# Two heads' weight products taken out of the round loop and put between the maxima of the second cross attention

### Which function is being tuned?

```python
x = _layernorm(x + _L0_attn_ref(x, ...))            # prefix linear attention
x = _layernorm(x + _L0_xattn_ref(x, ctx_512, ...))  # causal cross attention
x = _layernorm(x + _L0_ffn_ref(x, W1, W2))
x = _layernorm(x + _L1_attn_ref(x, ...))            # "a1": 32 heads, rotary, quantised weights
x = _layernorm(x + _L1_xattn_ref(x, ctx_512, ...))  # fifth block
x = _layernorm(x + _L1_ffn_ref(x, ...))

# the fifth block: 16 heads over 1444 keys of width 64, softmax over all keys
q_hk = (hidden_q @ Wq.T).reshape(b, s, H, K)
q_big = jnp.einsum('bshk,hkq->bshq', q_hk, w_kc_q)
kv_rope = kv_c * cos[None] + _rotate_half(kv_c) * sin[None]
q_r = jnp.einsum('bshq,hqr->bhsr', q_big, W_qr)
k_r = jnp.einsum('bld,hdr->bhlr', kv_rope, W_kr)
attn = jax.nn.softmax(jnp.einsum('bhsr,bhlr->bhsl', q_r, k_r), axis=-1)
ctx_c = jnp.einsum('bhsl,bld->bhsd', attn, kv_rope)
ctx_lat = jnp.einsum('bhsd,hkd->bshk', ctx_c, w_kc_kv)
out = ctx_lat.reshape(b, s, H * K) @ Wo.T
```

### Which lines change?

Heads 14 and 15 (thirds 42 to 47) leave the front. The remaining 42 thirds are spread over the same points. Third 42 now stands ahead of the first unit's queries, 43 after the layer norms, 44 to 47 behind the maxima 0 to 3. The fillers behind the queries are halved (8 matmuls to 4), and those behind each of the six maxima (4 to 2). Bank 3 is kept from the work items until third 47, so the first maximum goes to banks 4 and 5 in place of 3 and 4; the first user of bank 3, and the shift row, wait for head 15's store.

```diff
-        PREPARE = {prep_points[n * len(prep_points) // (3 * HX)]: n for n in range(3 * HX)}
-        assert len(PREPARE) == 3 * HX
+
+        PREP_EARLY = 3 * (HX - 2)
+        PREPARE = {prep_points[n * len(prep_points) // PREP_EARLY]: n for n in range(PREP_EARLY)}
+        assert len(PREPARE) == PREP_EARLY
...
-        FILL_TURN, FILL_QUERY, FILL_MAX, FILL_ROW, FILL_CHUNK = 4, 4, 2, 4, 4
+        FILL_TURN, FILL_QUERY, FILL_MAX, FILL_ROW, FILL_CHUNK = 4, 2, 1, 4, 4
...
-            return ends[:1] + [("turn", 0, 0)] + late + [("query", 0, 0)] + ends[1:] \
-                + maxima_of(0, 0, MAXIMA) + [("row", 0, 0), ("query", 1, 0)] \
-                + [("chunk", 0, 0), ("chunk", 1, 0)]
+            prep = [("prep", n, 0) for n in range(PREP_EARLY, 3 * HX)]
+            items = ends[:1] + [("turn", 0, 0)] + late + prep[:1] + [("query", 0, 0)] + ends[1:] + prep[1:2]
+            for k in range(MAXIMA):
+                items += maxima_of(0, k, k + 1) + prep[2 + k:3 + k]
+            return items + [("row", 0, 0), ("query", 1, 0)] + [("chunk", 0, 0), ("chunk", 1, 0)]
...
+        prepared = ITEMS.index(("prep", 3 * HX - 1, 0))
+        HEAD_BANK = 3
...
-                free = [b for b in WORK if b != held and (at > switch or b not in LATE_BANKS)]
+                free = [b for b in WORK if b != held and (at > switch or b not in LATE_BANKS) and (at > prepared or b != HEAD_BANK)]
...
+                if HEAD_BANK in first_use[item]:
+                    pe.wait_ge(sem("head_stored"), HX)
...
+                    if what == "prep":
+                        prepare_head(i)
                     if what == "row" and i == 0:
+                        pe.wait_ge(sem("head_stored"), HX)
                         fill(FILL_ROW)
...
-            pe.wait_ge(sem("head_stored"), HX)
+            pe.wait_ge(sem("head_stored"), HX - 2)
             walk(ITEMS)
...
+                    elif what == "prep":
+                        prepare_head(i)
```

### What did one profiled run look like?

How to read it: one execution, slowest core, us unless ns; L and a number is a source line. 1 busy time by engine, 2 the same in 40 slices (tenths; PEclk the granted TensorE clock), 3 DMA queues, 4 the chain that set the end, 5 groups by cost and what they waited for, 6 DMA issues and landing times.

```text
span 550.8 us, 10074 instructions; the slowest of 8 cores (542.1 to 550.8 us)
## 1 busy us (share of the span) xinstructions
PE 497.5 (90%) x3854; PEld 361.0 (66%) x3854; DVE 337.3 (61%) x634; ACT 230.0 (42%) x631; POOL 266.5 (48%) x251
## 2 busy tenths in 40 slices
PE   4989888997989999889998989989889989799896
PEld 3856567876767677756665558655658756565585
DVE  0476767468336667776777755577566697485233
ACT  1623433125235565315564533365243455445200
POOL 8144511233484320117897836377383577298401
PEclk9999989999779999999999999999989999999999
DMA  7940000012112222700000000000000000000000
GB/s 229 280 121 1 2 1 1 0 35 68 35 33 69 68 68 71 261 1 0 1 2 2 0 1 1 1 9 1 1 1 0 2 8 1 1 1 1 2 1 15
DMA packets 13010, 19.27 MB, mean 35 GB/s; under 512 B 2367, under 2 KB 9232, under 8 KB 12834
## 3 DMA queue, kind: packets, MB, share of 16 engines
q1 hardware_dynamic: 12962, 18.62, 11.2%
HBM read 18.20 MB, written 0.41 MB: 34 GB/s over the span
## 4 chain that ended last, share of the span: by engine, by line
PE 69%; DVE 14%; ACT 9%; issue 5%; DMA 1%; POOL 1%; SPq 0%; POOLq 0%; ACTq 0%; DVEq 0%
PE psum L598 65%; DVE pmax L1384 3%; PE psum L687 2%; ACT prob_ring L965 2%; ACT probsT L965 1%; DVE drec L1394 1%; ACT hid L965 1%; DMA a_bo<-in_L_attn_bo 1%; DVE xf_tok L1176 1%; ACT q_hl L965 1%; PE psum L636 1%; PE psum L777 1%; ACT reluq L965 0%; DVE stat L1168 0%; DVE kblock L1331 0%
## 5 line engine op out<-in xcount | busy, mean ns | idle before, releaser
L965 ACT ACTIVATE prob_ring<-psum 120x400 f32<-120x400 f32 (+2 forms) x224 | 101.3, 467 | 156.8 <-PE psum L598 151.8
L1529 POOL TENSOR_TENSOR scores<-scores,prob_ring 120x800 f32<-120x800 f32 x63 | 119.3, 1894 | 24.5 <-ACT prob_ring L965 19.2
L1384 DVE TENSOR_REDUCE pmax<-psum 100x2 f32<-100x960 f32 (+1 forms) x96 | 107.1, 1155 | 22.7 <-PE psum L598 22.2
L598 PE MATMUL psum<-prob_ring,ctx_tok 120*64 120x200 f32 (+1 forms) x768 | 76.7, 342 | 0.0
L598 PE MATMUL psum<-q_hl,hid 128*120 128x400 f16 (+1 forms) x192 | 67.7, 352 | 5.6 <-ACT prob_ring L965 2.8
L598 PEld LDWEIGHTS psum<-prob_ring,ctx_tok 120*64 120x64 f32 (+1 forms) x768 | 51.5, 138 | 21.6 <-issue 9.9
L598 PE MATMUL psum<-hid,q_hl 128*100 128x480 f16 (+1 forms) x192 | 55.4, 370 | 9.9 <-DVE pmax L1384 6.0
L598 PEld LDWEIGHTS psum<-q_hl,hid 128*120 128x120 f16 (+1 forms) x192 | 25.3, 132 | 39.4 <-ACT prob_ring L965 20.2
L598 PE MATMUL psum<-q_hm,kblock 65*121 65x400 f16 (+1 forms) x144 | 48.1, 334 | 0.0
L1452 POOL TENSOR_TENSOR kblock<-expq,rows_sb 128x400 f16<-128x400 f16 x32 | 26.5, 852 | 40.6 <-PE psum L598 28.2
L1529 POOL TENSOR_TENSOR scores<-prob_ring 121x800 f32<-121x800 f32 x16 | 30.1, 1884 | 32.7 <-ACT prob_ring L965 32.2
(11 more groups left out here) (186 smaller groups left out, 907.6 us busy)
## 6 DMA issues: line engine op xcount, KB each, us to landing
prob_ring<-in_head_w SPq DMA_DIRECT2D x16, 288.0 KB, 2.7
f_W<-in_L_ffn_W SPq DMA_DIRECT2D x2, 1024.0 KB, 11.3
prob_ring<-in_head_w SPq DMA_DIRECT2D x16, 96.0 KB, 2.7
ctx_tok<-in_ctx SPq DMA_DIRECT2D x4, 360.0 KB
a_weights<-in_a_weights SPq DMA_DIRECT2D x1, 1024.0 KB
prob_ring<-in_head_w SPq DMA_DIRECT2D x16, 64.0 KB, 2.7
f_W<-in_L_ffn_w_gate SPq DMA_DIRECT2D x1, 1024.0 KB, 5.9
a_weights<-in_L_ffn_w_up SPq DMA_DIRECT2D x1, 1024.0 KB, 8.0
```

The source lines that it names most:

```text
L598: return nc.tensor.matmul(out, lhsT, rhs, start=start, stop=stop)
L965: return nc.scalar.activation(out, in_, func, **kw)
L1384: V.tensor_reduce(pmax[:, 2 * heads:2 * heads + 2, piece:piece + 1], w[0:T, :, 0:chunk_at((piece + 1) * CPIECE) - chunk_at(piece * CPIECE) ...
L1529: G.tensor_tensor(psums[0:K, :, :], old[0:K, :, :], prob[g % 4][0:K, :, :], ALU.add)\
```

### How long did it take before?

| | |
|---|---|
| time, median of 3 runs | 553.77 us (550.51 to 553.79) |
| profiled execution, its own time | 552.55 us |
| span of its slowest core (core 2) | 550.8 us |
| spans of cores 0, 1, 3, 4, 5 and their granted clock | 542.1 to 543.9 us, 0.995 to 0.996 |
| spans of cores 2, 6, 7 and their granted clock | 550.8, 549.2, 549.0 us; 0.979, 0.983, 0.985 |
| busy: TensorE, VectorE, ScalarE, GpSimd | 497.5, 337.3, 230.0, 266.5 us |
| share of the chain that ended last: TensorE, VectorE, ScalarE | 69%, 14%, 9% |

### What did the forecast say?

The prediction took TensorE to bound the front's rounds and VectorE the opening. Its terms, 0.4 + 0.8 + 1.8 - 3.0, came to about zero, so it forecast 553.2 us, 8 times in 10 between 547.5 and 558.5.

### Faster or slower?

The edit saved 0.73% of the run time.

The changed kernel takes 549.67 us (median of 15 runs, 545.72 to 550.64) against 553.46 us for the kernel before (15 runs): ratio 0.9927, 95% interval 0.9904 to 0.995, so 0.7% faster. The forecast was 553.2 us, 547.5 to 558.5.

A forecast was written before the change was run, and what follows sets the result against it.

The forecast's parts named there:

- the sum: Over front and opening: 0.4 + 0.8 + 1.8 - 3.0 us, about zero; the rest of the doubt is the clock.
- the front would free four microseconds of TensorE, three quarters of them on the path: minus 3.0: Front: two heads hold TensorE for 4.0 us; some thirds stood in waits, so three quarters count, minus 3.0 us.
- the third ahead of the queries costs 0.4 and the first maximum comes 0.8 later: Opening: third 42 on the path, plus 0.4 us; first maximum's matmuls wait for slot 3's layer norm, plus 0.8.
- gaps of 0.3, 0.6 and 0.9 between the maxima, plus 1.8: Opening: VectorE waits between maxima, with third 45 and maximum 4 waiting for head stores, plus 1.8 us.
- The doubt that fewer thirds may end or move the stretches at half clock: Front: changed TensorE pauses may end or move low-clock stretches; three cores took 549 to 551 us, others 542 to 544.
- The strongest way to the other side: Opening or front: waiting TensorE lowers its clock, time ends at 561 us; slower by over 1% had chance 0.16.

### Why the time came out within the range, though the sum was off

**The main cause.** The kernel gained 3.8 us (553.46 to 549.67) because the thirds that stayed in the front (a third is one of the three steps that form a head's weight products) got other places, and its slowest cores lost less to half clock. Moving the two heads brought nothing by itself: at full clock it saves 1.2 us in the front and costs 3.3 in the opening, the stretch from the last stages of the front over the six maxima of the fifth block. With the two heads moved and the fillers halved, but the other 42 thirds at their old places, the kernel took 556.17 us, slower than before. With all 48 thirds kept in the front, the fillers of before and a single third moved by one point, it took 548.23 us (ratio 0.9923, the change has 0.9927): that third had held ScalarE back from loading the exponential's table (1.28 us), TensorE paused for 1.44 us, and behind the pause some cores ran some 7 us at half clock. A middle core took 543.2 us before and after the change; the slowest took 551.5 and then 547.9.

In steps: with the moved heads' work left out and the other thirds respaced, the kernel took 542.35 us, 10.9 less than before; with it in the opening behind full fillers 546.69; with the fillers halved, as in the change, 549.67. The opening takes 4.3 back, and the halved fillers another 3.0 by these medians (1.7 by the ratios to the kernel before, as the last two did not run side by side).

The slowest cores of the two profiles show the same sum, each stretch as after less before. Front at full clock: -5.1. Half clock in the front: before, the slowest core took 178.4 us from first to last row maximum where a core at full clock took 170.4, and after there was none: -8.0. Of this, 6.4 are the two long stretches that the new places removed; 1.6 are a short one at 74 to 78 us, which some cores also have with the new places and which the slowest core of this one execution happened not to have. The way to the first maximum +1.3, the maxima at full clock +2.0, the same at half clock +4.3 (12.8 us against 8.5), the rest +0.8. That is -4.7 in all, and the two cores differ by 4.7 counted from their first row maxima.

**The forecast that the front would free four microseconds of TensorE, three quarters of them on the path: minus 3.0.** This term was mis-sized, and the reason was too simple. The front gained 5.1 us at full clock. With the same six thirds gone but the other 42 at their old places it gained 1.2: the last thirds stood where TensorE, without them, waits for VectorE and ScalarE (busy for 7.87 us of ten in place of 9.45). The other 3.9 come with the new places. They take a third away from ahead of ScalarE's table load; that one move alone brings 1.9 us at its place and 1.2 at the end of the front. The rest, 2.7 us, was not taken apart: the thinning of the rounds that TensorE fills can be at most part of it, since 0.9 of the lead was there before the first "a1" round. The forecast priced a mean third and did not ask which places lost one, nor what stood behind a third in ScalarE's order. The ScalarE copies of the two heads that left had no part in it: with them left out alone, the front took 180.1 us, as before.

**The forecast that the third ahead of the queries costs 0.4 and the first maximum comes 0.8 later.** This was right: from the last stage's output to the first maximum it was 4.0 us before and 5.4 after, 1.3 more against 1.2. VectorE waits 0.70 us because the first maximum now uses a bank that is free only after slot 3's layer norm.

**The forecast of gaps of 0.3, 0.6 and 0.9 between the maxima, plus 1.8.** This was right, on a core at full clock: 0.16, 0.64 and 0.87 us, and 8.5 us in place of 6.5. The last gap is the wait for the store of head 15 before bank 3 is used.

**The doubt that fewer thirds may end or move the stretches at half clock.** It stood beside the sum, with no term, and it was the larger half. With the old places three of eight cores had long stretches between 137 and 163 us before, two with the copies left out and three with only the heads moved; in the three kernels with the new places no core of 24 had them. A pair of them costs 6.4 us (176.8 against 170.4 us between first and last row maximum) and one alone 3.2. The later of the two went when the one third was moved; the earlier stayed on three cores. New in the changed kernel is a stretch at 125 to 129 us on five of eight cores that costs 1.6.

**The strongest way to the other side: thirds between the maxima leave TensorE waiting and the clock falls in the opening.** The fall came on seven of eight cores, its price (561 us) did not. The maxima are paced by VectorE, so 13 us of half clock there cost 4.3 us. The thirds between the maxima do not bring it by themselves: with them in place and the fillers back, no core of eight had it. The forecast gave the halved fillers no price in clock.

So the sum of zero was wrong in one direction: the front's gain was 2.1 us too small, and half clock was left out on both sides, -8.0 in the front and +4.3 in the opening of the slowest core. That the time still came out only 0.6% below the forecast is luck in part: the two clock terms cancel by half, and which cores fall where differs from execution to execution. The range held because it had been made wide for the clock.

On the clock, the Trainium skill ("TensorE: Matmul & The Clock Gate", Part 1, "What's actually happening") says that a monitor halves the array's clock by how busy the array has lately been, and that it doesn't start anew with a kernel. The traces agree in the two levels, 1.00 and 0.50. That cores with the same program differ would fit it; no run here tests why they do.

### What carries over to other kernels?

Before removing or moving filler work that looks free, count what it does for the clock: 16 fillers less shortened the maxima by 0.7 us at full clock and cost the kernel 1.7 to 3.0 us. When small pieces of work are spread over many points, their places matter as much as their number: the same 42 pieces cost 6.5 us more at other points, in part because one of them stood ahead of a table load in ScalarE's order. On the table load the Trainium skill ("ScalarE: Activation LUTs", "What ACT_TABLE_LOAD costs") gives about 1283 ns, whichever set is loaded; the traces agree with 1.28 us. Look at what each engine must do before the critical step, in order, and put nothing that waits on another engine ahead of it. On eight cores the time is that of the slowest, so read the clock of every core by single microseconds, not only the mean, and do so over the whole span: a short stretch far from the change can be taken for part of its effect.

### What did the runs show of the hardware that was not expected?

The clock fell behind short pauses. On core 2 before, whose clock fell at 139 and at 156 us, TensorE's pauses of more than a microsecond between 120 and 166 us were of 1.52 us ahead of 126.54, of 1.57 ahead of 136.81 and of 1.44 ahead of 154.15; the rest of the time it was all but busy. Taking the last one away took the fall at 156 away. Other cores of the same program came through the same pauses at full clock: three of eight fell before, and five of eight after at 125 us, behind one pause of 1.75 us (core 0 had that very pause, did not fall there, and fell at 226). The clock of core 2 before also fell at 74 us, where no wait of TensorE in the 20 us ahead was longer than 0.49 us; it was busy for 8.13 of the ten microseconds from 64, and core 5, which did not fall, for 8.13 as well. What decides which cores fall, the runs don't show.

Once low, the clock stayed so for 3 to 4 us or for 7 us in the front and for up to 14 us in the opening, although TensorE was counted busy for all 5.00 us of the windows at 140 and 230 us.
